# Graph layer on one core: the weight row of the messages moves from SBUF to a PSUM bank

### Which function is being tuned?

```python
h = jnp.maximum(_layernorm(x, axis=-1), 0.0)
Wd, Ws, ww = (Wm[:H], Wm[H:2 * H], Wm[2 * H])
msgs = z[edge_dst] @ Wd + z[edge_src] @ Ws + edge_weight[:, None] * ww[None, :] + bm   # z is h
agg = jax.ops.segment_max(msgs, edge_dst, num_segments=n)
agg = jnp.where(deg[:, None] > 0, agg, 0)
hidden = jax.nn.relu(z @ W1a + agg @ W1b + b1)
out = x + hidden @ W2 + b2
```

### What does the change do?

`ww`, spread over all partitions, is copied once from SBUF into bank 3 of PSUM, and `message` reads that copy as its first input; its other tensor input and its output (`gath`) stay in SBUF. A small matmul result, `ps_shifted`, moves from bank 3 to bank 1, and a wait of TensorE moves ahead of its matmul.

```diff
-        ps_shifted = ps[:, 3, 0:NS]
+        ps_shifted = ps[:, 1, 0:NS]
+        ps_ww = ps[:, 3, 0:D]
...
+        ww_spread = sem("ww_spread")
...
             dve.wait_ge(ww_in, 16)
+            nc.vector.tensor_copy(ps_ww, ww_b[:, :]).then_inc(ww_spread, 1)
...
                 nc.vector.scalar_tensor_tensor(
-                    out=gath[:, s, j, :], in0=ww_b[:, :], scalar=w_sb[:, bass.ds(i * PER_LOOP + s * G + j, 1)],
+                    out=gath[:, s, j, :], in0=ps_ww, scalar=w_sb[:, bass.ds(i * PER_LOOP + s * G + j, 1)],
                     in1=gath[:, s, j, :], op0=ALU.mult, op1=ALU.add).then_inc(edge_step, 1)
...
             dve.wait_ge(weights_in, 16 * WEIGHTS)
+            dve.wait_ge(ww_spread, 1)
             edge_pass(0, 0, 1, first=True)
...
             pe.wait_ge(count_step, 1)
+            pe.wait_ge(p_taken, NTG)
             nc.tensor.matmul(ps_shifted, shift_m[:, :], count_a[:, :], start=True, stop=True).then_inc(shifted, 1)
             pe.wait_ge(sel_made, 2)
-            pe.wait_ge(p_taken, NTG)
```

### Where does the old version spend its time?

How to read it: one execution, slowest core, us unless ns; L and a number is a source line. 1 busy time by engine, 2 the same in 40 slices (tenths; PEclk the granted TensorE clock), 3 DMA queues, 4 the chain that set the end, 5 groups by cost and what they waited for, 6 DMA issues and landing times.

```text
span 1074.5 us, 22115 instructions
## 1 busy us (share of the span) xinstructions
PE 956.0 (89%) x5152; PEld 479.4 (45%) x5250; DVE 840.1 (78%) x3075; ACT 518.4 (48%) x1814; POOL 797.2 (74%) x839
## 2 busy tenths in 40 slices
PE   7596999999999999999999999999999999600587
PEld 6343444444444444444444444444444444300355
DVE  7585888879878888797987978878887688664675
ACT  5456544654466345653366434664356524715022
POOL 6676777777777777777777777777777777777674
PEclk9798999999999999999999999999999999855699
DMA  7622444444434443444344543444434443423233
GB/s 287 197 57 71 133 131 111 121 130 140 111 121 139 131 125 114 131 140 131 119 125 126 149 130 102 138 131 139 124 111 136 121 133 108 130 86 110 64 107 99
DMA packets 79502, 134.57 MB, mean 125 GB/s; under 512 B 18491, under 2 KB 32443, under 8 KB 79396
## 3 DMA queue, kind: packets, MB, share of 16 engines
q0 software_dynamic: 24992, 51.23, 19.4%
q1 hardware_dynamic: 34246, 63.56, 16.5%
q10 hardware_dynamic: 20158, 18.80, 6.2%
HBM read 69.31 MB, written 61.00 MB: 121 GB/s over the span
## 4 chain that ended last, share of the span: by engine, by line
PE 72%; POOL 9%; DVE 7%; issue 6%; DMA 3%; ACT 1%; DVEq 1%; POOLq 0%; SPq 0%
PE ps L980 66%; POOL gath L397 5%; POOL gath L416 3%; PE ps L1001 2%; PE ps L969 2%; DVE runm L734 1%; DVE gath L726 1%; DVE hot L699 1%; PE ps L991 1%; DMA gath<-m_tab,last_i 1%; PE ps L961 1%; DMA gath<-q_tab,src_idx 1%; DVE arena L565 1%; POOL gath L381 1%; DVE xs L795 1%
## 5 line engine op out<-in xcount | busy, mean ns | idle before, releaser
L397 POOL DMA_INDIRECT gath<-q_tab,src_idx x732 | 726.7, 993 | 238.5 <-issue 202.7
L980 PE MATMUL ps<-hot,arena 128*128 128x512 bf16 x3577 | 808.7, 381 | 9.9 <-DVE hot L699 4.6
L980 PEld LDWEIGHTS ps<-hot,arena 128*128 128x128 bf16 x3675 | 355.0, 98 | 440.1 <-issue 19.4
L699 DVE TENSOR_SCALAR hot<-code 128x512 bf16<-128x512 bf16 x1225 | 299.1, 301 | 71.2 <-PE ps L980 66.0
L497 ACT ACTIVATE a_sign<-a_row,minus_a 128x128 bf16<-128x128 f32 x832 | 322.1, 387 | 55.9 <-issue 44.0
L726 DVE SCALAR_TENSOR_TENSOR gath<-ww_b,w_sb,gath 128x128 f32<-128x128 f32 x732 | 237.2, 343 | 89.4 <-DMA gath<-q_tab,src_idx 55.7
L734 DVE SCALAR_TENSOR_TENSOR runm<-runm,keep,gath 128x128 f32<-128x128 f32 x731 | 251.9, 345 | 23.0 <-issue 2.4
L499 ACT ACTIVATE b_sign<-b_row,dst_sb 128x50 bf16<-128x50 f32 x832 | 267.4, 321 | 0.0
L508 ACT COPY turned_rows<-ps 128x512 f32<-128x512 f32 x25 | 14.7, 586 | 326.5 <-PE ps L991 311.8
L416 POOL DMA_INDIRECT gath<-m_tab,last_i x49 | 47.0, 959 | 19.6 <-issue 12.5
L969 PE MATMUL ps<-b_sign,a_sign 128*128 128x50 bf16 x832 | 38.4, 186 | 21.0 <-ACT b_sign L499 21.0
(11 more groups left out here) (114 smaller groups left out, 360.5 us busy)
## 6 DMA issues: line engine op xcount, KB each, us to landing
m_tab<-runm SPq DMA_DIRECT2D x183, 256.0 KB, 2.3
gath<-q_tab,src_idx POOLq DMA_INDIRECT x732, 2.8
m_tab<-turned_rows ACTq DMA_DIRECT2D x25, 256.0 KB, 2.7
src_rows<-in_src_dram ACTq DMA_DIRECT2D x23, 256.0 KB
keep_rows<-keep_tab ACTq DMA_DIRECT2D x23, 256.0 KB
xs<-in_x_dram SPq DMA_DIRECT2D x7, 448.0 KB, 7.8
hT<-runm SPq DMA_DIRECT2D x7, 448.0 KB, 3.9
q_tab<-pm SPq DMA_DIRECT2D x7, 448.0 KB, 3.9
```

Source lines behind the costliest of these rows:

```text
L397: pool.indirect_dma_start(gath[:, s, j, :], None, q_tab, bass.IndirectOffsetOnAxis(src_idx[:, k:k + 1], 0)).then_inc(last_gathered[j] if n ...
L699: nc.vector.tensor_scalar(hot[:, place, :], code[:, :], float(t), None, ALU.is_equal).then_inc(hot_made, 1)
L980: last = nc.tensor.matmul(ps_pick[half], pieces[:, t, k, :], hot[:, place, :], start=False, stop=t == NT - 1 and k == 2)
```

### What were the times without the change?

| | |
|---|---|
| profiled execution: time / span | 1077.16 us / 1074.5 us |
| TensorE busy | 956.0 us (89%) |
| VectorE busy | 840.1 us (78%) |
| GpSimd busy | 797.2 us (74%) |
| ScalarE busy | 518.4 us (48%) |
| last one-hot matmul (line 980) starts | 928.7 us |
| last edge gather (line 397) starts | 996.1 us |
| GpSimd's waits for VectorE's maxima before edge gathers, 100 to 925 us | 22.7 us in 50 waits, the longest 5.5 us |

### Faster or slower?

The kernel needs nearly the same time, 0.41% less.

With the change the kernel takes 1072.93 us (median of seven runs, 1071.30 to 1074.76) against 1077.09 us before (seven runs, the three shown ahead among them): a ratio of 0.9959, 95% interval 0.9946 to 0.9973, or some 4 us faster. The profiled execution has a span of 1069.5 us, 5.0 us less than before.

The account below looks back on a forecast made before the run. GpSimd's almost unbroken edge gathers were taken to bound the kernel. Of 36 us of excess gather length the messages' share was 11 us, lowered to a 6.5 us saving, with VectorE unchanged: 1069.6 us, range 1062 to 1076.

Parts of the forecast that it names:

- That an input in PSUM frees the gather: Messages beside edge gathers: with one input out of SBUF, a message stops contending with GpSimd's reads; taken from the skill.
- That VectorE itself neither gains nor loses: Messages on VectorE: reading one input from PSUM costs the same, 346 ns against 343 by line 876.
- The rival by which reading PSUM beside TensorE's writes would lengthen each message by 70 ns: Messages: slots freed later, GpSimd waits more than it saves, about 1080 us; chance of slower 0.07.
- That what shortens a gather moves the end: Edge gathers, first to last: GpSimd works almost without a pause and the final stage follows, so shorter gathers end the kernel earlier.
- the term: Messages' part of the gathers' excess length: 30% or 11 us by busy time, taken as 6.5 us saved.
- The sum: All edge gathers: about 39 us excess, some 3 us from long additions, 36 us shared among messages, one-hots and maxima.

### Why was the prediction right?

The forecast was 1069.6 us within 1062 to 1076, faster. The measured 1072.93 us lies inside, on the forecast side. The gain was 4.2 us by the medians, where 6.5 us was forecast.

**The main cause.** The change makes the kernel faster because an indirect gather of GpSimd that begins while VectorE runs an instruction with two tensor inputs in SBUF is held up, and a message no longer is one. Of the gathers that began beside a message 35% took 0.98 us or more before, and 0% after; of those that began 50 to 200 ns after its start, 50 of 64 before and none of 83 after. With only the weight row put back into SBUF and all else of the change kept, the kernel took 1077.57 us and the mean gather 993 ns again. With the running maximum's input moved to PSUM as well, the gathers beside a maximum became short in their turn (41% to 1%) and the kernel took 1069.58 us.

**That an input in PSUM frees the gather.** This step was taken from the Trainium skill ("SBUF — State Buffer", Who interferes with whom), since no row before the change showed it. The runs now do: in a kernel of gathers alone beside back-to-back messages with one input in PSUM, 48 gathers had a mean of 0.941 us, the same as beside an idle VectorE; beside messages with both inputs in SBUF one gather was kept waiting for 57.71 us. This agrees with the rule.

**That VectorE itself neither gains nor loses.** Right: the messages went from 343 to 340 ns, as the last stage's operation with a PSUM input (346 ns) let one expect. The rival by which reading PSUM beside TensorE's writes would lengthen each message by 70 ns did not come about.

**That what shortens a gather moves the end.** This is the step that was too simple. It read GpSimd as working almost without a pause from first to last. That holds after 400 us, where no wait before a gather is over 0.34 us. Earlier GpSimd is at times ahead of VectorE and finds no free slot in its ring. Up to the wait at 102 us nothing that the gathers gain counts: there VectorE sets the time, held up by TensorE. From there to the last gather the gathers were 8.1 us shorter, and 5.7 us of it arrived; 1.4 us went into a wait for a slot at 234 us and 1.0 us into a pause at 318 us of unknown cause, neither of which the kernel before has. Late in the run the step holds: seven additions of the output bias with two SBUF inputs lengthened four late gathers by 3.2 us, and leaving out the 7.1 us of additions made the kernel 2.3 us faster (interval 1.2 to 3.4 us), near what the gathers had lost and far from what VectorE saved.

**The size of the term.** The sum took 36 us of excess in the gathers' length, put 11 us of it on the messages by their share of VectorE's busy time, and lowered that to 6.5 us by judgement. The messages' share measured 4.7 us (4.9 to 0.2 us, from 110 to 990 us), and 0.5 us more in one gather at 111.7 us, which messages and maxima together had kept for 1.53 us and which took 1.00 us after the change. The sum had overlooked that about 8 us of the excess lie before 110 us, where gathers met other long additions (the gather at 51.2 us took 1.75 us) and where a gain does not count. Within the rest the one-hot tiles did carry more than their share, as the forecast said: a gather that began beside one was 61 ns longer on average, beside a message 35 ns.

The other 2.9 us of the 8.1 were not in the sum at all. Three gathers in place of four fell beside the bias additions (0.9 us; with the weight row put back there were four again). The rest came about because gathers met one-hot tiles and other instructions at other moments, and how much of it returns in another execution was not measured. So the mechanism was right, but that the total came within 3.3 us owes something to luck: a term that was 1.3 us too large, savings that were not forecast and waits that were not forecast partly cancelled.

### What carries over to other kernels?

Where GpSimd issues gathers all the time, look at the start of each gather in the timeline and at what VectorE runs there: a VectorE instruction with two tensor inputs in SBUF costs GpSimd time that its own row never shows, and a constant operand parked in a free PSUM bank can remove it at no cost to VectorE. Before counting the whole saving, find out in which stretch the freed engine is really behind; where it is ahead, its ring turns the saving into waiting. And compare such a wait in several traces before putting its growth down to the change.

### What did the runs show of the hardware?

In this kernel only the start of a gather was sensitive. Of the 125 gathers from 110 to 990 us that began with VectorE idle (by the instructions' own times, kernel before), one took 0.98 us or more; in 32 of them a message with two SBUF inputs began later in the same gather, and none of these took over 0.947 us. What counts is where in VectorE's instruction the gather begins: within the first 50 ns of a message, or more than 200 ns after its start, no gather was lengthened beyond 0.96 us; in between the mean was 1.02 us.

An uninterrupted run of VectorE instructions with two SBUF inputs can shut a gather out altogether: 57.71 us, twice, until the 224 instructions, 263 ns apart, were over. In the layer the same instructions, alternating with maxima in groups of eight, mostly cost a gather only about 0.1 us (the gather at 111.7 us lost 0.6 us), and seven bias additions of 1 us in a row let a gather through every 2.0 us. What lets it through there and not in the long run of equal instructions was not tried.

One-hot tiles, which have a single tensor input, also lengthen a gather, by 80 ns when they run back to back, and never shut it out. Why they do it and a message with a single SBUF input does not, no run tried. They are the largest part of what is left in this kernel: 208 x 58 ns = 12 us of the gathers' 19 us above 0.941 us after the change, counted from 110 to 990 us.
